# A new order of the setup on four engines in an attention and expert kernel

## The diff under test

On TensorE, Wo is turned before the transposes of image 0, with 3 `keep_warm` products ahead of it and 4 behind it in place of 9 ahead; the sums of the gate weights (`ps_wgsum`) and the transposes of image 1 stand between the query of image 0 and `fold_logits`. On ScalarE, `transposed_x(1)` and `normalised_x(2)` come before the first split of w1. On VectorE, the statistics of image 2 come after the first remainder, the masks after `x_low(1)`, those of image 3 after the maxima of image 0, and `query_low(1)` before `weights_both(0)`. On GpSimd, one w1 remainder comes before the rstd of image 3.

```diff
--- before.py
+++ after.py
@@ -49,7 +49,7 @@
 NOWHERE = 2 * N
 X_GROUPS = tuple((2 * i, 2 * i + 2) for i in range(B))
 SETUP_GROUPS = 5
-WARM_UP, WARM_WAIT = 10, 9
+WARM_UP, WARM_EYE, WARM_X = 10, 3, 4
 EARLY = B - 3
 W1_TURNS = (3, 4, 5, 6)
 W1_LOW = {4: (0,), 5: (1,), 6: (2, 3)}
@@ -469,8 +469,8 @@
                     step.then_inc(w1_split, 1)
 
             first_rstd(2)
+            first_w1_low(0)
             first_rstd(3)
-            first_w1_low(0)
             first_w1_low(1)
             first_rstd(4)
 
@@ -744,27 +744,28 @@
                 step = product(ps_q[:, d, :], wq_sb, wk_sb, chunk[d], whole)
             step.then_inc(fold_a, 1)
 
-            keep_warm(WARM_WAIT)
+            keep_warm(WARM_EYE)
             pe.wait_ge(eye_in, 32)
-            transpose_x(0)
             for c in range(DC):
                 for m in range(DC):
                     step = nc.tensor.transpose(ps_s[:, m, c * P:(c + 1) * P], wo_sb[:, c, m * P:(m + 1) * P], ident)
             step.then_inc(fold_wo, 1)
+            keep_warm(WARM_X)
+            transpose_x(0)
 
             pe.wait_ge(bq_in, 16)
             for d in range(DC):
                 step = product(ps_qbias[:, d:d + 1], wk_sb, bq_sb[:, :].unsqueeze(2), chunk[d], whole)
             step.then_inc(qbias_made, 1)
+            pe.wait_ge(a_ready, 1)
+            query(0)
             pe.wait_ge(wg_in, 16)
             for c in range(DC):
                 step = nc.tensor.matmul(ps_wgsum, ones_wide[:, :], wg_sb[:, c, :], start=c == 0, stop=c == DC - 1)
             step.then_inc(wgsum_made, 1)
-            pe.wait_ge(a_ready, 1)
-            query(0)
+            transpose_x(1)
             pe.wait_ge(wgc_ready, 1)
             fold_logits()
-            transpose_x(1)
             pe.wait_ge(wo_ready, 1)
             scores(0)
             fold_values()
@@ -979,14 +980,14 @@
             query(0)
             act.wait_ge(wgc_ready, 1)
             nc.scalar.activation(m_high[:, :, VW:MW], wgc[:, :, 0:E], ACT.Copy).then_inc(gate_m_high_ready, 1)
+            transposed_x(1)
+            normalised_x(2)
             split_w1(0, which=[0])
-            transposed_x(1)
             split_w1(0, which=[1])
             exponentials(0, [0])
             act.wait_ge(fold_m, 1)
             nc.scalar.activation(m_high[:, :, 0:VW], ps_v[:, :, 0:VW], ACT.Copy).then_inc(m_high_ready, 1)
             exponentials(0, [1])
-            normalised_x(2)
             query(1)
             values(0)
             for i in range(1, B - 1):
@@ -1169,16 +1170,14 @@
             dve.wait_ge(a_high_ready, 1)
             nc.vector.scalar_tensor_tensor(a_low[:, :, :], ps_q, -1.0, a_high[:, :, :].bitcast(f32), ALU.mult, ALU.subtract).then_inc(a_ready, 1)
             spread()
-            first_norm(2)
             x_low(0)
             dve.wait_ge(qbias_made, 1)
             nc.vector.tensor_scalar(qbias[:, :], ps_qbias, -1.0, None, ALU.mult).then_inc(qbias_ready, 1)
+            first_norm(2)
             dve.wait_ge(wgsum_made, 1)
             setup.done(nc.vector.scalar_tensor_tensor(wgc[:, :, 0:E], ps_wgsum.unsqueeze(1).to_broadcast([P, DC, E]), -1.0 / D,
                                                       wg_sb[:, :, :], ALU.mult, ALU.add))
             dve.sem_inc(wgc_ready, 1)
-            masks()
-            first_norm(3)
             query_low(0)
             dve.wait_ge(wo_wgc_made, 1)
             nc.vector.tensor_copy(woT[:, :, D:VW], ps_wo_wgc).then_inc(wo_wgc_ready, 1)
@@ -1274,13 +1273,16 @@
 
 
             x_low(1)
+            masks()
+            setup.done()
             maxima(0, 0)
             maxima(0, 1)
+            first_norm(3)
             dve.wait_ge(m_high_ready, 1)
             low_part(m_low[:, :, 0:VW], ps_v[:, :, 0:VW], m_high[:, :, 0:VW]).then_inc(m_ready, 1)
             first_norm(4)
+            query_low(1)
             weights_both(0)
-            query_low(1)
             bias_rows()
             for i in range(1, B - 1):
                 turn(i)
```

## The computation

```python
def reference(x, Wq, bq, Wk, bk, Wv, bv, Wo, bo, sigma, wg, w1, w2):
    # x: 8 images, 16 x 16 tokens, 256 channels, float32
    y = ln(x)                                   # over channels, eps 1e-6
    q, k, v = y @ Wq.T + bq, y @ Wk.T + bk, y @ Wv.T + bv
    # attention along each row and, apart from it, along each column of an image
    r = softmax(q.k (same row)    - dist(w)/(2 sigma^2)) @ v
    c = softmax(q.k (same column) - dist(h)/(2 sigma^2)) @ v
    x = x + (r + c) @ Wo.T + bo
    t = ln(x)                                   # eps 1e-5
    gates = softmax(t @ wg)                     # 8 experts, the best one per token,
    # capacity 256 tokens each, in order of the tokens
    # expert e: relu(t @ w1[e]) @ w2[e]; w1[e] 256x1024, w2[e] 1024x256
    return x + gate * expert(t)
```

## Baseline

| what | value |
|---|---|
| time, median of 3 | 185.8 us (185.64 to 186.1) |
| profiled execution | 186.05 us, span 184.2 us |
| granted TensorE clock, mean | 0.994 |
| PE busy | 175.4 us (95%) |
| DVE busy | 137.4 us (75%) |
| ACT busy | 113.7 us (62%) |
| POOL busy | 87.8 us (48%) |
| chain that ended last, by engine | PE 84%, DVE 8%, DMA 3% |
| `m_low` remainder on VectorE | 19.93 to 20.64 us, after 1.00 us idle |

### Its profile

How to read it: one execution, slowest core, us unless ns; L and a number is a source line. 1 busy time by engine, 2 the same in 40 slices (tenths; PEclk the granted TensorE clock), 3 DMA queues, 4 the chain that set the end, 5 groups by cost and what they waited for, 6 DMA issues and landing times.

```text
span 184.2 us, 3926 instructions
## 1 busy us (share of the span) xinstructions
PE 175.4 (95%) x1372; PEld 168.9 (92%) x1372; DVE 137.4 (75%) x408; ACT 113.7 (62%) x275; POOL 87.8 (48%) x141
## 2 busy tenths in 40 slices
PE   7989999999999999999999999999999999999980
PEld 7888999999998998689999999999999999999970
DVE  0597768899898889776657999499976988947420
ACT  3347867869768687824659893595945929363000
POOL 4276373887978988576052344405324043040052
PEclk9999999999999999999999999999999999999997
DMA  5898896721211129495699229284194671700010
GB/s 168 224 367 268 287 256 177 299 89 61 92 59 57 71 78 280 152 282 182 183 342 305 105 83 384 103 262 197 62 332 175 185 276 53 231 32 17 4 69 28
DMA packets 23861, 31.67 MB, mean 172 GB/s; under 512 B 2728, under 2 KB 20649, under 8 KB 23840
## 3 DMA queue, kind: packets, MB, share of 16 engines
q1 hardware_dynamic: 21264, 26.32, 43.7%
q0 software_dynamic: 1616, 4.24, 6.5%
q10 hardware_dynamic: 960, 0.85, 1.4%
HBM read 23.02 MB, written 8.55 MB: 171 GB/s over the span
## 4 chain that ended last, share of the span: by engine, by line
PE 84%; DVE 8%; DMA 3%; issue 1%; POOLq 1%; SPq 0%; ACT 0%; DVEq 0%
PE banks_v L618 8%; PE banks_v L625 8%; PE banks_v L619 8%; PE banks_o L690 7%; PE bank_q L625 4%; PE bank_s L625 4%; PE bank_q L618 4%; PE bank_q L619 4%; PE bank_pT L625 4%; PE bank_pT L618 4%; PE bank_pT L619 4%; PE bank_s L618 4%; PE bank_s L619 4%; DMA sl<-in_x 3%; PE bank_xT L625 2%; PE bank_xT L618 2%
## 5 line engine op out<-in xcount | busy, mean ns | idle before, releaser
L579 POOL DMA_INDIRECT out<-y,goal x16 | 17.0, 1065 | 32.5 <-DVE y L1362 19.1
L966 ACT ACTIVATE w_high<-w_in_sb 128x1024 fp32r<-128x1024 f32 x22 | 22.9, 1056 | 3.7 <-DMA w_in_sb<-in_L_ffn_w 3.7
L569 POOL TENSOR_SCALAR var_g<-ss_g 128x2 f32<-128x2 f32 x8 | 4.9, 614 | 32.7 <-ACT s_row L1046 17.1
L1340 DVE TENSOR_TENSOR w_low<-w_in_sb,w_high 128x1024 fp32r<-128x1024 f32 x12 | 14.7, 1222 | 5.7 <-ACT w_high L966 5.6
L503 POOL DMA_INDIRECT slots<-row,slot x14 | 14.4, 1028 | 6.7 <-DVE slot L1259 3.3
L690 PE MATMUL banks_o<-vx,pT 128*128 128x266 f32 x64 | 16.5, 397 | 0.2 <-issue 0.2
L1067 ACT ACTIVATE h_high<-bank_xT 128x512 fp32r<-128x512 f32 x8 | 4.7, 594 | 18.4 <-PE bank_xT L625 18.4
L618 PE MATMUL banks_v<-w_high,h_high 128*128 128x256 f32 x64 | 16.0, 287 | 0.0
L619 PE MATMUL banks_v<-w_high,h_low 128*128 128x256 f32 x64 | 15.7, 283 | 0.0
L618 PE MATMUL bank_pT<-w_high,h_high 128*128 128x256 f32 x56 | 14.0, 287 | 0.0
L619 PE MATMUL bank_pT<-w_high,h_low 128*128 128x256 f32 x56 | 13.7, 283 | 0.0
(11 more groups left out here) (244 smaller groups left out, 650.6 us busy)
## 6 DMA issues: line engine op xcount, KB each, us to landing
w_in_sb<-in_L_ffn_w SPq DMA_DIRECT2D x12, 1024.0 KB, 6.6
vx<-in_L_ffn_w SPq DMA_DIRECT2D x4, 1024.0 KB, 5.9
sl<-slots SPq DMA_DIRECT2D x9, 266.0 KB, 4.6
slots<-empty SPq DMA_DIRECT2D x8, 266.0 KB, 3.8
sl<-in_x SPq DMA_DIRECT2D x8, 256.0 KB, 7.1
out<-row SPq DMA_DIRECT2D x7, 256.0 KB, 2.1
table_in<-in_tables SPq DMA_DIRECT2D x1, 292.0 KB, 6.0
w_in_sb<-in_L_conv_Wk SPq DMA_DIRECT2D x1, 256.0 KB, 3.5
```

Source lines behind the costliest of these rows:

```text
L579: nc.gpsimd.indirect_dma_start(out_rows, bass.IndirectOffsetOnAxis(ap=goal[j][:, c:c + 1].bitcast(u32), axis=0), y[j][:, c, :], None, boun ...
L966: nc.scalar.activation(high[e % 2][:, half, :], raw[:, half, :], ACT.Copy).then_inc(ready, 1)
L1340: step = nc.vector.tensor_tensor(w1_low[e % 2][:, c, :], w1_in_sb[:, c, :], w1_high[e % 2][:, c, :].bitcast(f32), ALU.subtract)
```

## Timing with the edit

The kernel needs nearly the same time, 0.45% less.

The changed kernel takes 184.83 us (median of 5, 184.74 to 185.36) against 185.8 us (median of 5, 185.64 to 186.32). The ratio is 0.9955 with a 95% interval of 0.9941 to 0.997, so 0.84 us less (0.56 to 1.10). The profiled execution took 185.36 us with a span of 183.6 us, and 186.05 us with 184.2 us before.

What follows compares the result with a forecast made beforehand. TensorE runs almost without a gap once image 0's values product begins, so only the stretch before it counts. Gains of 0.64, 0.4 and 0.35 us less 0.44 give about 0.95, hence 184.9 us, range 184.3 to 185.7.

Steps and rivals of the forecast that it cites:

- What the values product of image 0 starts earlier comes off the total: TensorE runs almost without a gap after this product's start at 21.64 us; whatever it starts earlier should shorten the kernel.
- The VectorE-bound pieces near 50 us: Later pieces of the profile bound by VectorE; they follow TensorE's own products and should shift along, so little is lost.
- TensorE's wait inside the query, for the remainder of x, goes: Query product of image 0: its 0.42 us wait mostly goes, as statistics of image 2 no longer precede the remainder; 0.4 us.
- TensorE's own order gives 0.64 us and costs 0.44: Query starts near 11.0 us instead of 11.64, no longer behind Wo and gate sums; gate sums behind it cost 0.44.
- The identity lands at 8.2 us and the transposes of image 0 start near 9.6: TensorE's setup: Wo turned first, then four idle products; the transposes start near 9.6 us against 9.48, delayed by 0.15.
- TensorE's stall inside the scores, for the query remainder, goes: Scores of image 0: stall of 0.30 us, 0.45 with weight loads, goes as masks and statistics move; 0.35 in the sum.
- The remainder of the folded values is ready in time: Before the values product: high part made about when it was, and VectorE does 1.2 us of statistics while it waits.
- the danger: GpSimd's w1 subtractions stretch VectorE's work by 1.5 us or more; folded values' remainder after 21.9 us, kernel 186.5; slower 0.09.
- The sum: Setup up to the values product: 0.64 + 0.4 - 0.44 + 0.35, about 0.95 us; that product starts near 20.7 us.

## Looking back

### Why the prediction was right, and where a step missed

The prediction was 184.9 us (184.3 to 185.7), faster with 0.77; measured were 184.83 us and a ratio of 0.9955. The main cause is VectorE's order together with ScalarE's: VectorE makes the remainders of x, then of the query, before statistics and masks, and ScalarE hands it xT_high of image 1 before it splits w1. In the kernel before, the chain that ended last ran through VectorE's list from the landing of image 1's x at 7.98 us to the last pass of the scores at 16.10 us; in the kernel after it is on TensorE. With those two lists alone in the old kernel the ratio was 0.9962 and, run again, 0.9952, and the values product of image 0 started at 20.95 us, against 20.98 with the whole change and 21.64 before. TensorE's idle time between 9 and 19 us fell from 1.21 to 0.01 us.

**What the values product of image 0 starts earlier comes off the total: right.** The product starts 0.66 us earlier, the span ends 0.6 us earlier and the profiled execution took 0.69 us less. The VectorE-bound pieces near 50 us only shift along, as forecast: a slot computation of 1.25 us at 49.31 before is one of 1.24 us at 48.63 after.

**TensorE's wait inside the query, for the remainder of x, goes: right, and priced too low.** I gave it 0.4 us. It is gone in the profile after. With the statistics of image 2 alone put back ahead of that remainder the ratio was 0.9996 in place of 0.9955, so the step is worth about 0.8 us (margin some 0.45), most or all of the gain. I had priced the wait as it stood, 0.42 us. But the change also lets the query start earlier, and then the wait for an unmoved remainder is longer: 1.17 us in that run. An earlier start and a removed wait are not two independent terms; the first is worth nothing without the second, as the chain through VectorE says.

**TensorE's own order gives 0.64 us and costs 0.44: the step that missed.** I had the query start at 11.0 us in place of 11.64, gave back 0.44 us for the gate sums behind it, and kept a net 0.2 us. The start itself can be had: 10.88 and 10.95 us in the two profiles that kept TensorE's new list and had a quicker first weight product (with the statistics of image 2, or all of VectorE's list, put back), 11.47 in the profile after, where that product took 2.79 us and not the 1.89 of before. But the net showed nothing: the kernel with TensorE's and GpSimd's old lists was as fast, within some 0.4 us. It starts the query at 11.82 and still begins the folded values at 16.46, against 11.47 and 16.49 with the whole change.

**The identity lands at 8.2 us and the transposes of image 0 start near 9.6: right where TensorE was at full pace.** In the profile after, Wo was turned only at 8.76 us and image 0 at 10.09. With VectorE's list put back, where the first weight product was at full pace, Wo was turned from 8.19 us on, when the identity landed, and the transposes followed at 9.57.

**TensorE's stall inside the scores, for the query remainder, goes: right.** The last pass at 15.53 us has no wait. With VectorE's old list and all else new, that wait grew to 1.5 us and the kernel took 188.96 us, ratio 1.0135, with a short fall of the clock in three of four executions; the one without it took 187.23 us. No run moves the masks and statistics of image 3 alone, so what this term is worth by itself stays open.

**The remainder of the folded values is ready in time: right, for a reason I left out.** The low part `m_low` ended at 20.20 us, 0.78 us before the values product started. I argued that its high part is made about when it was. What holds it up is longer: the masks and maxima now wait for the remainder of image 1, and that for ScalarE's xT_high. With ScalarE's list alone put back, TensorE waited 0.74 us for m_low and the kernel took 186.81 us, ratio 1.0059. With VectorE's list alone moved it took 187.01 us, ratio 1.0063. So three of the four new lists, without ScalarE's, are slower than none; the forecast named the danger (that remainder after 21.9 us) but blamed GpSimd for it, and not the order of ScalarE.

**The sum: near, and in part by luck.** 0.95 us forecast, 0.66 in the profiles, 0.84 by the ratio (0.56 to 1.10). It was not added up from what the parts then measured: the remainder's step was worth about 0.8 us and not 0.4, TensorE's net 0.2 us did not show, and the term for the scores was never measured alone. On a chain through VectorE such terms do not add. The expectations for the partial kernels, made with the same sums, were too small for ScalarE's list (1 us expected, 1.9 us measured) and for VectorE's alone (0.4 us expected, 1.2 us measured): they stopped at the first late product, and a late VectorE went on to delay the next ones (with VectorE's list alone the output product of image 0 came at 27.45 us where it had been at 26.99, though the values product started at the same time).

### What to carry to other kernels

When a list is reordered, follow each moved block to what it now stands behind on every other engine; here ScalarE's two moves turned a loss of 0.6% into a gain of 0.45%. Put remainders that TensorE waits for ahead of statistics and masks that it needs only later, and price a wait from the new start of the waiting product, not from its length in the old trace. A gain of an earlier start on the bound engine should be counted only after asking which operand then comes last; the chain that ended last answers that before anything is changed, and here it held no work of TensorE from 7.98 to 16.10 us.

### What the runs showed of the hardware

**After a wait of one microsecond the clock can fall, and that costs four to five.** With the statistics of image 2 put back ahead of the first remainder, the granted clock by stretch was (columns: stretch, its length, then busy us and instructions of PE, PEld, DVE, ACT and POOL, granted clock, DMA share, GB/s):

```profile
11.00:12.00 1.00, 0.59 (x4) 0.38 (x4) 0.93 (x5) 1.00 (x3) 1.00 (x2) 1.00 1.10 418
12.00:13.00 1.00, 0.24 (x1) 0.24 (x2) 0.77 (x4) 0.20 (x1) 0.75 (x3) 0.84 1.04 417
13.00:15.00 2.00, 2.00 (x11) 2.00 (x11) 0.00 (x0) 0.07 (x1) 0.32 (x2) 0.50 1.02 378
15.00:18.00 3.00, 3.00 (x16) 3.00 (x16) 1.07 (x4) 2.51 (x7) 0.00 (x0) 0.50 0.80 248
18.00:22.00 4.00, 4.00 (x16) 3.68 (x17) 2.88 (x12) 2.37 (x5) 1.83 (x1) 0.50 0.31 101
```

TensorE was busy for 0.59 and then 0.24 us of two microseconds, and its granted clock fell from 1.00 to 0.50, the 1.2 GHz level, and stayed there to 22 us though TensorE was fully busy. This execution's span was 188.8 us, against 183.4 to 184.1 us in seven others of the same kernel. Five of its 13 executions took 189.13 to 190.69 us at a mean clock of 0.967 to 0.975, and one of the 17 of the kernel before, run beside it, took 189.31 us at 0.975. With VectorE's old list it fell likewise after TensorE had been busy for 0.52 of the 2 us from 16 on. By the Trainium skill ("TensorE: Matmul & The Clock Gate", section "What's actually happening") the array's default is the throttled state and activity releases it, at one of two rates; 1.00 and 0.50 in these rows agree with the two rates, and 0.84 is the row in which it fell.

**The first weight product has no fixed pace.** Before, and then after:

```profile
5.05 1.89 PE L604 MATMUL bank_q<-w_in_sb 128*128 128x256 f32 x8
```

```profile
5.47 2.79 PE L604 MATMUL bank_q<-w_in_sb 128*128 128x256 f32 x8
```

The same 8 instructions took 1.89 and 2.79 us, though TensorE's list ahead of them is the same. The 20 idle products ahead of them took 4.18 us in the profile before, 0.21 us each, and 18 later ones 2.17 us, 0.12 each, so TensorE starts at little more than half its pace and reaches the full one at a moment that varies. The profile's clock column shows 1.00 all through, and so can't settle the cause.

**A tiny operation can take five times as long.** In the profile after, VectorE's negated mean took 0.86 us, and an operation of the same size right behind it 0.15:

```profile
20.73 1.28 POOL L467 TENSOR_TENSOR w_low<-w_in_sb,w_high 128x512 fp32r<-128x512 f32 x1
...
21.18 0.86 DVE L1135 TENSOR_SCALAR mean_token<-mean_var 128x2 f32<-128x2 f32 x1
...
21.96 0.15 DVE L1136 TENSOR_SCALAR var_eps<-mean_var 128x2 f32<-128x2 f32 x1
```

It ended at 22.04, as GpSimd's subtraction did (22.01). The Trainium skill ("SBUF — State Buffer", section "Who interferes with whom") names a port pair of VectorE and GpSimd that one of them holds exclusively; the common end agrees with that. It was not on TensorE's path there. In the kernel before such an operation was on the path: VectorE's negated mean of image 2 took 0.61 us beside a GpSimd operation, and the first remainder stood right behind it.

```profile
11.43 0.61 POOL L460 TENSOR_TENSOR bo_wide<-bo_cols,ones_wide 128x256 f32<-128x256 f32 x1
11.46 0.61 DVE L1134 TENSOR_SCALAR mean_token<-mean_var 128x2 f32<-128x2 f32 x1
```

Both end within 0.03 us of each other. At the 0.17 us that the same operation took at 9.08 us, the remainder would have come some 0.44 us earlier (an estimate from these two rows), as long as TensorE's wait of 0.42 us for it. In the kernel after, with the statistics behind the remainder, it took 0.17 us (at 13.17 us).
